# Attention 1's opening in another order, key blocks copied by DMA, FFN weight maxima two tiles later

## What was changed

In attention 1 every lag behind the weighing is shorter by one. GpSimd issues the gathers and additions of tiles 0 and 1 before it clears anything. The values move on VectorE from the front to step 5 (from other PSUM banks, since the rough score now uses theirs), and the first masks to steps 3 and 4. The masks are computed for batch 0 alone; for batches 1 to 3 GpSimd zeroes KD, and SyncE copies the diagonal blocks, one DMA for each of eight heads. Parameter loads are split between ScalarE's and SyncE's queues. In the expert stage the maxima, scales and roundings are two steps later.

```diff
@@ SyncE
-            run([(0, load)], {1: [load_params], 2: [load_late], 8: [turn_row], 9: [turn_weights]})
+            def copy_blocks(heads):
+                def body():
+                    sp.wait_ge(ps_["cleared"], B + 1)
+                    sp.wait_ge(ps_["high_done"], 3)
+                    sp.wait_ge(ps_["low_done"], 3)
+                    for h in heads:
+                        rows = slice(h * (D // H), (h + 1) * (D // H))
+                        sp.dma_start(KD[rows, 1:B, :, :, h * KEYS:(h + 1) * KEYS].rearrange("p b m n k -> p (b m n) k"),
+                                     pr["k16"][rows, 1:B, :, :, :].rearrange("p b m n k -> p (b m n) k")
+                                     ).then_inc(ps_["blocks"], 16)
+                return body
+            run([(0, load)], {3: [load_bv, load_late], 7: [copy_blocks(range(4))], 9: [copy_blocks(range(4, 8))],
+                              13: [turn_row], 14: [turn_weights]})
@@ TensorE
-                if i % TPB == 0:
-                    pe.wait_ge(ps_["hi_masked"], 2 * (b + 1))
                 if i == 0:
-                    pe.wait_ge(ps_["v_done"], 2 * B + 2)
+                    pe.wait_ge(ps_["hi_masked"], 2)
+                if i == TPB:
+                    pe.wait_ge(ps_["blocks"], 128)
-            run([(6, transpose_top), (4, transpose_x), (8, transpose_o), (5, query), (7, values), (5, rough), (8, project),
-                 (6, exact)])
+            run([(5, transpose_top), (3, transpose_x), (7, transpose_o), (4, query), (6, values), (4, rough), (7, project),
+                 (5, exact)])
@@ ScalarE
-            act.wait_ge(ps_["loaded"], 64)
+            act.dma_start(pr["wq"][:, :, :], d["wq1"]).then_inc(ps_["loaded"], 16)
+            act.dma_start(pr["mask"][:, :], d["mask16"]).then_inc(ps_["loaded"], 16)
+            act.dma_start(pr["bqrow"][:, :], d["bqrow"]).then_inc(ps_["loaded"], 16)
+            act.wait_ge(ps_["loaded"], 48)
@@ GpSimd
+            def zero(b):
+                def body():
+                    nc.gpsimd.memset(KD[:, b, :, :, :].rearrange("p m k c -> p (m k c)").bitcast(F32), 0.0
+                                     ).then_inc(ps_["cleared"], 1)
+                return body
-            run([(0, gather), (1, add_shared), (4, add_bo), (9, power(mv2, rstd2, stats_out, rstd_out, xn4_done)),
-                 (2, power(mv, rstd, stats_in, rstd_in, xn_done))],
-                {4: [mask_low(0)], 11: [mask_low(1)], 19: [mask_low(2)], 27: [mask_low(3)]})
+            gather(0, 0)
+            add_shared(0, 0)
+            gather(1, 1)
+            add_shared(1, 1)
+            clear()
+            power_in(0, 0)
+            gather(2, 0)
+            add_shared(2, 0)
+            power_in(1, 1)
+            mask_low(0)()
+            gather(3, 1)
+            run([(0, gather), (1, add_shared), (2, power_in), (8, power(mv2, rstd2, stats_out, rstd_out, xn4_done)),
+                 (4, add_bo)],
+                {4: [zero(1)], 5: [zero(2)], 6: [zero(3)]},
+                {gather: 4, add_shared: 3, power_in: 2})
@@ VectorE
-                {1: [masks_first], 14: [sigmoid], 10: [mask_high(1)], 18: [mask_high(2)], 26: [mask_high(3)]})
+                {3: [masks_first], 4: [mask_high(0)], 5: [values_first], 14: [sigmoid]})
@@ expert stage
-        PEELED = 12
+        PEELED = 14
-                          SHARED + 10: round_gate_up(0), SHARED + 11: round_gate_up(1), SHARED + 12: round_down})
+                          SHARED + 12: round_gate_up(0), SHARED + 13: round_gate_up(1), SHARED + 14: round_down})
-                          SHARED + 5: maxima(0), SHARED + 6: maxima(1), SHARED + 7: maxima_down, SHARED + 8: scales,
-                          SHARED + 9: inverses})
+                          SHARED + 7: maxima(0), SHARED + 8: maxima(1), SHARED + 9: maxima_down, SHARED + 10: scales,
+                          SHARED + 11: inverses})
```

More of the change, by code:

```diff
@@ L1053, in prepare_second @@
         "bqrow": sb("bqrow", [P, D]), "bq16": sb("bq16", [P, D], F16), "bv": sb("bv", [P, D]),
-        "k32": sb("k32", [P, DC, B * KEYS]), "k16": sb("k16", [P, 2, DC, B * KEYS], F16),
+        "k32": sb("k32", [P, DC, B * KEYS]), "k16": sb("k16", [P, B, DC, 2, KEYS], F16),
     }
-    names = ("kv_ready high_done low_done hi_masked lo_masked cleared v_done loaded late_loaded "
+    names = ("kv_ready blocks high_done low_done hi_masked lo_masked cleared v_done loaded late_loaded "
              "w_turned row_ready sig_ready")
@@ L1115, in attention_second, with v_of, run @@
          bo_added, x_out, stats_out, rstd_out, shift_out, xn4_done) = (sem(n) for n in names.split())
+        def v_of(b):
+            return (psO, psW)[b // 2][:, b % 2 * D:(b % 2 + 1) * D]
         block = ctx.enter_context(nc.Block())
-        def run(stages, extra=None):
+        def run(stages, extra=None, done=None):
+            done = done or {}
             for t in range(NT + max(lag for lag, _ in stages)):
@@ L1124, in run @@
                 for lag, body in stages:
-                    if 0 <= t - lag < NT:
+                    if done.get(body, 0) <= t - lag < NT:
                         body(t - lag, (t - lag) % 2)
@@ L1129, in _, with load_bv @@
         def _(sp):
[L1130 to L1134, removed]
+            def load_bv():
+                sp.dma_start(pr["bv"][:, :], d["bv1"]).then_inc(ps_["late_loaded"], 16)
             def load(i, par):
@@ L1152, in turn_row @@
                 sp.dma_start(drow[:, :], d["dsc"][0:1, :].to_broadcast([P, D])).then_inc(ps_["row_ready"], 16)
-            run([(0, load)], {1: [load_params], 2: [load_late], 8: [turn_row], 9: [turn_weights]})
+            run([(0, load)], {3: [load_bv, load_late], 7: [copy_blocks(range(4))], 9: [copy_blocks(range(4, 8))],
+                              13: [turn_row], 14: [turn_weights]})
+            sp.wait_ge(ps_["blocks"], 128)
             sp.wait_ge(ps_["row_ready"], 16)
@@ L1166, in _ @@
                 for m in range(DC):
-                    last = nc.tensor.matmul(psS[:, b * D:(b + 1) * D], ctx2[:, m, b, :], wv[:, m, :],
+                    last = nc.tensor.matmul(v_of(b), ctx2[:, m, b, :], wv[:, m, :],
                                             start=m == 0, stop=m == DC - 1)
@@ L1229, in exact @@
                     pe.wait_ge(ps_["low_done"], 2)
-                    pe.wait_ge(ps_["late_loaded"], 48)
-                if i % TPB == 0:
-                    pe.wait_ge(ps_["lo_masked"], 2 * (b + 1))
+                    pe.wait_ge(ps_["late_loaded"], 64)
+                if i == 0:
+                    pe.wait_ge(ps_["lo_masked"], 2)
                 pe.wait_ge(q_lo, i + 1)
@@ L1247, in values @@
                 b = i // TPB
+                if i == 0:
+                    pe.wait_ge(ps_["v_done"], 2 * B + 2)
                 pe.wait_ge(exp_done, i + 1)
@@ L1275, in _ @@
             act.wait_ge(ps_["low_done"], 2)
-            nc.scalar.activation(pr["k16"][:, 0, :, :], pr["k32"][:, :, :], ACT.Copy).then_inc(ps_["high_done"], 1)
+            nc.scalar.activation(pr["k16"][:, :, :, 0, :], pr["k32"][:, :, :].rearrange("p m (b k) -> p b m k", k=KEYS),
+                                 ACT.Copy).then_inc(ps_["high_done"], 1)
             def sigmoid():
@@ L1331, in exps @@
                 nc.scalar.activation(pT[:, par, :], psE[:, :], ACT.Exp, scale=UNSCALE).then_inc(exp_done, 1)
-            run([(7, exps), (6, copy_top), (4, x_high), (3, minus_mean(nmean, rstd, shift, rstd_in, shift_in, xn_done)),
-                 (8, o_copy), (10, minus_mean(nmean2, rstd2, shift2, rstd_out, shift_out, xn4_done)), (5, q_high),
-                 (3, normal_x), (10, normal_out)],
+            run([(6, exps), (5, copy_top), (3, x_high), (2, minus_mean(nmean, rstd, shift, rstd_in, shift_in, xn_done)),
+                 (7, o_copy), (9, minus_mean(nmean2, rstd2, shift2, rstd_out, shift_out, xn4_done)), (4, q_high),
+                 (2, normal_x), (9, normal_out)],
                 {13: [sigmoid]})
@@ L1338, in _, with clear @@
         def _(pool):
-            nc.gpsimd.memset(top[:, :, :], 0.0).then_inc(ps_["cleared"], 1)
-            nc.gpsimd.memset(VD[:, :, :, :], 0.0).then_inc(ps_["cleared"], 1)
+            def clear():
+                nc.gpsimd.memset(top[:, :, :], 0.0).then_inc(ps_["cleared"], 1)
+                nc.gpsimd.memset(VD[:, :, :, :], 0.0).then_inc(ps_["cleared"], 1)
             def mask_low(b):
@@ L1345, in body @@
                     for m in range(DC):
-                        src = pr["k16"][:, 1, m, b * KEYS:(b + 1) * KEYS].unsqueeze(1).to_broadcast([P, 8, KEYS])
+                        src = pr["k16"][:, b, m, 1, :].unsqueeze(1).to_broadcast([P, 8, KEYS])
                         nc.gpsimd.tensor_tensor(KD[:, b, m, 1, :].rearrange("p (h k) -> p h k", k=KEYS), src,
@@ L1369, in add_bo @@
                 if i == 0:
-                    pool.wait_ge(ps_["late_loaded"], 48)
+                    pool.wait_ge(ps_["late_loaded"], 64)
                 pool.wait_ge(xn_done, i + 1)
```

(40 more changed lines are left out.)

## The program it belongs to

```python
x = x + xattn0(layernorm(x), ctx)      # 8 heads, 256 features, swishmax
x = x + moe_ffn(layernorm(x))          # 8 experts, top 2, and a shared one
x = x + xattn1(layernorm(x), ctx, ctx) # 16 heads of 16 features, softmax over 64 keys
x = x + quantised_ffn(layernorm(x))    # int8 fake quantisation, inner width 704
# x: (4, 1024, 256), ctx: (4, 64, 256), float32
```

## Where the time went without the edit

| | |
|---|---|
| median of 3 runs | 1178.45 us (1175.54 to 1182.92) |
| the profiled execution | 1177.07 us, span 1175.3 us |
| busy: PE, DVE, ACT, POOL | 1062.8, 787.0, 571.1, 447.3 us |
| attention 1 | from about 811 to 1056 us |
| granted clock, 823.7 to 837.6 us | 0.50 |
| PE busy, 900 to 1030 us | 124.70 of 130 us |

### Profiler output for the unedited kernel

How to read it: one execution, slowest core, us unless ns; L and a number is a source line. 1 busy time by engine, 2 the same in 40 slices (tenths; PEclk the granted TensorE clock), 3 DMA queues, 4 the chain that set the end, 5 groups by cost and what they waited for, 6 DMA issues and landing times. The chain is left out here.

```text
span 1175.3 us, 28508 instructions
## 1 busy us (share of the span) xinstructions
PE 1062.8 (90%) x9308; PEld 887.0 (75%) x9309; DVE 787.0 (67%) x1891; ACT 571.1 (49%) x1328; POOL 447.3 (38%) x555
## 2 busy tenths in 40 slices
PE   5789998889999989999999999997499999995957
PEld 4556776678888878888888888886389898982324
DVE  4788997588777546555445554453688889855858
ACT  4467776467766323533323333321245454535974
POOL 2458887138880000100000000002776767514656
PEclk9899999899999999999999999999599999997979
DMA  5169965248873442122211222123342222100004
GB/s 197 51 211 301 287 187 160 101 134 228 231 224 90 111 113 64 44 55 55 54 45 45 54 54 54 50 62 117 94 120 84 78 86 78 42 2 1 1 1 143
DMA packets 141533, 120.62 MB, mean 103 GB/s; under 512 B 73312, under 2 KB 129888, under 8 KB 141296
## 3 DMA queue, kind: packets, MB, share of 16 engines
q1 hardware_dynamic: 133104, 95.53, 29.1%
q0 software_dynamic: 7600, 22.20, 6.0%
q10 hardware_dynamic: 720, 1.47, 0.3%
HBM read 56.90 MB, written 46.73 MB: 88 GB/s over the span
## 5 line engine op out<-in xcount | busy, mean ns | idle before, releaser
L1820 ACT ACTIVATE e_h<-e_psH,e_b 128x256 f32<-128x256 f32 x440 | 184.1, 471 | 326.1 <-PE e_psH L1777 232.9
L1777 PE MATMUL e_psH<-eT,W_all 128*128 128x256 f16 x2640 | 303.6, 276 | 10.0 <-ACT e_h L1820 6.6
L1793 PE MATMUL e_psY<-W_all,e_h 128*128 (+1 forms) x2640 | 297.0, 273 | 0.0
L1777 PEld LDWEIGHTS e_psH<-eT,W_all 128*128 (+1 forms) x2640 | 260.7, 99 | 44.3 <-issue 7.8
L1793 PEld LDWEIGHTS e_psY<-W_all,e_h 128*128 128x128 f16 x2640 | 258.3, 98 | 29.9
L1950 DVE TENSOR_TENSOR e_h<-e_h 128x512 f16<-128x512 f32 x220 | 152.9, 695 | 7.6
L1948 DVE CAST e_h<-e_h 128x512 f16<-128x512 f32 x220 | 95.4, 434 | 78.7 <-ACT e_h L1820 75.0
L1959 DVE SCALAR_TENSOR_TENSOR e_y_out<-e_psY,e_b 128x256 f32<-128x256 f32 x110 | 41.4, 418 | 124.7 <-PE e_psY L1793 124.6
L1339 POOL MEMSET a_top<- 128x256 f32 x1 | 0.3, 311 | 313.7 <-POOLq L1523 313.7
L1357 POOL DMA_INDIRECT a_y_exp<-y_dram,pos x64 | 62.4, 976 | 59.1 <-DVE xall L1442 48.9
L1331 ACT ACTIVATE a_pT<-a_psE 128x1024 f32<-128x1024 f32 x32 | 32.8, 1025 | 101.3 <-PE a_psE L1243 101.3
(11 more groups left out here) (227 smaller groups left out, 1825.9 us busy)
## 6 DMA issues: line engine op xcount, KB each, us to landing
y_dram<-e_y_out SPq DMA_DIRECT2D x55, 256.0 KB, 2.3
xs_dram<-zero SPq DMA_DIRECT2D x32, 312.0 KB
stage<-in_w SPq DMA_DIRECT2D x18, 512.0 KB, 3.9
W_all<-in_w SPq DMA_DIRECT2D x16, 512.0 KB, 5.6
a_x_in<-in_x SPq DMA_DIRECT2D x32, 128.0 KB, 2.9
a_x_res<-in_x SPq DMA_DIRECT2D x32, 128.0 KB, 2.9
x_dram<-a_x_out SPq DMA_DIRECT2D x32, 128.0 KB, 3.7
xs_dram<-a_xs SPq DMA_DIRECT2D x32, 128.0 KB, 2.9
```

The lines of the kernel that those rows point to most:

```text
L1777: last = nc.tensor.matmul(psH[u][:, k * SLOT:(k + 1) * SLOT], flatW[:, bass.ds(e * 4096 + ((m * 2 + wh) * 1024 + f * P), P)], xT[:, four, ...
L1793: last = nc.tensor.matmul(psY[par][:, r * D:(r + 1) * D], h16[:, par, hh, f * SLOT + r * P:f * SLOT + (r + 1) * P], flatW[:, bass.ds(e * 4 ...
L1820: nc.scalar.activation(h32[:, u % 2, k * SLOT:(k + 1) * SLOT], psH[u][:, k * SLOT:(k + 1) * SLOT], ACT.Relu, bias=b1[:, bass.ds(e * FC + 2 ...
```

## Timing with the edit

The edit cost 7.1% of the run time.

| | before | changed |
|---|---|---|
| median | 1178.68 us (1175.54 to 1182.92, 4 runs) | 1260.77 us (1259.43 to 1262.97, 4 runs) |
| ratio | | 1.0705, 95% interval 1.0679 to 1.0731 |
| profiled execution, span | 1177.07, 1175.3 us | 1259.43, 1257.6 us |
| first rough score starts | 841.3 us | 830.2 us |
| last rough score starts | 1041.4 us | 1124.9 us |

What follows compares the result with a forecast made beforehand. The prediction took PE as the limit of attention 1's steady part, latency in its opening and one PE stall in the expert stage; gains of 11 - 1 + 4.5 + 4.5 = 19 us gave 1159 us, range 1152 to 1170.

Steps and rivals of the forecast that it cites:

- Nothing is taken off PE's own work: Steady part of attention 1: TensorE (PE) is the limit and its own work stays the same, so no gain there.
- The opening: Start of attention 1: tile 0 weighed earlier, first rough score near 830 us, 11 us earlier; zeroing KD gives 1 back.
- The batch starts: Attention 1, batches 1 to 3: copied blocks spare GpSimd's low mask and PE's idling for row maxima, 4 to 5 us.
- The experts: Expert stage: weights land before VectorE asks, the 3.19 us stall goes and the next matmul group shortens, about 4.5 us together.
- The copies as the way to a slower kernel: Eight block copies hold SyncE's queue or land late, costing two tile times (13 us): about 1187 us; slower chance 0.03.

## Afterwards

### Why the prediction was wrong

The forecast was 1159 us (range 1152 to 1170), the measured time 1260.77 us. The main cause is one thing that the forecast did not price: shortening all lags by one while the weighing kept its own took away the step between VectorE's weighing and ScalarE's use of its result. With those lags put back and all else of the change kept, the kernel took 1161.58 us, so that the other terms of the forecast gave 15 us where 19 stood in the sum; with the shorter lags alone on the kernel before, it took 1296.46 us (one run) against 1176.53.

- **"Nothing is taken off PE's own work", so its steady part stays.** This is the step that failed. It took a busy PE (124.70 of 130 us) as a limit that the new order would keep. PE's sequence is indeed unchanged, but its period went from 6.45 to 9.51 us per tile, since a ring of in-order engines needs longer: weighing, two gather issues, addition, power, shift, ScalarE's copy of the transposed output, VectorE's work from the low part of x over the row maxima to the next weighing. The diff shows before any run that the two lags become equal (2 and 2), so that the result must travel VectorE, GpSimd, ScalarE inside one step. The trace of the changed kernel gives the size: 4.5 us from the end of a weighing (1012.73) to VectorE's use of the copy (1017.26), 4.5 us of VectorE's own work to the next weighing, and 0.5 us for that. This is more than the 6.3 us per tile at which PE is the limit. Before, the power of a tile was done 0.4 us ahead of the shift that needs it (948.30 against 948.73), so even there little slack was left. With only ScalarE's two copies moved in front of the shifts the time was 1156.79 us at the same short lags, and PE was busy 100.00 us from 900 to 1000 us; with only GpSimd's power moved in front of its gathers it was 1194.69 us. Either cut shortens the same ring.
- **The opening, 11 us earlier at the first rough score, 1 us given back.** The forecast had the first rough score near 830 us from the opening alone. It did start at 830.2 us instead of 841.3, but by luck: 5.3 us of that came from the experts, which stood in the sum as a term of their own. From PE's first matmul of the stage to the first rough score it was 30.1 us before and 24.3 us in the changed kernel, 24.2 with the lags put back: the opening alone is worth 5.8 us where 10 stood in the sum. The weighing of tile 0 moved further than forecast (to 811.75 us from 823.73, where about 818.5 was named), but the way from there to the rough score did not get shorter: 18.5 us against 17.6. PE waited 7.26 us before the first rough score, because ScalarE's shift, waiting for GpSimd, stood ahead of the queries; with ScalarE's two copies moved ahead of the shifts it waited 0.56 us and started at 823.8 us.
- **The batch starts, 4 to 5 us.** With the lags put back, the stretch from first to last rough score took 194.0 us against 200.1 before, 6.1 us less, and PE waited 2.8 us for row maxima from 832 us on, against 8.1 in all before. The mechanism was right and the term somewhat small: before, the five tile steps around the three batch starts took 7.88, 6.92, 8.07, 6.94 and 8.04 us, 6.5 us over five of the usual 6.26, and such steps are gone where the blocks are copied. The row on which it rests agrees with the Trainium skill, page "SBUF — State Buffer", section "Who interferes with whom": a VectorE instruction with two SBUF inputs is held by a GpSimd instruction that reads SBUF. Here the weighing took 2.28 us beside the 2.26 us of the low mask and 0.48 us elsewhere.
- **The experts, 4.5 us.** In place of 15.28 us (430.67 to 445.95) the tile at the maxima took 10.48 us, 4.8 us less, and attention 1 began 5.3 us earlier (4.7 us with the lags put back). Right.
- **The copies as the way to a slower kernel** (a held queue or late landing). The eight copies of the diagonal blocks cost nothing that can be seen: with them and the old lags the kernel is 1.2% faster than before. The loss came from elsewhere and was, at 82 us, six times the 13 us named for two lost tile times.

The lower clock (0.84 from 900 to 1000 us) follows from the order: with ScalarE's two copies moved ahead, it is 1.00 there. It then adds to the loss. A tile step of the changed kernel at full clock (948.53 to 957.98 us, granted 1.00) took 9.45 us between rough scores; the step before it, at 0.71, took 10.18, and the four steps from 1046.74 to 1087.27 us, at 0.83 and 0.84, took 10.05 to 10.17. In these the rough score's two matmuls take 1.01 to 1.03 us instead of 0.6 and the output product 1.91 us instead of 1.03, and VectorE waits for both: 0.48 us for the product. So the ring alone is 9.45 us, and by these rows the low clock costs 0.6 to 0.7 us more in such a step. The Trainium skill, page "Perfetto Trace Analysis", section "Optimization Strategy", says that where the same gap repeats on the engine that should be saturated, buffers may be too few. The gap did repeat here (1.0 to 3.1 us before each rough score from 917 to 1097 us), but an order was the cause: it went with the buffers untouched.

### What to carry to other kernels

Lags in a software pipeline are slack between engines, not only latency at the ends: shortening them saves once and can cost in every step. Before changing one, write down for each result the step in which it is made and the step in which it is used; where the two become the same, follow the result through the in-order lists of all engines it crosses and add up the ring, with everything that stands in front of it, against the period of the limiting engine. And where a wait must be, put what others need in this step ahead of it: moving two instructions on ScalarE was worth 104 us, while the wait itself stayed at about 2.9 us a tile. With that order the short lags do pay: 1156.79 us against 1161.58 with the old lags and the old order.

### What the runs showed of the hardware

Masks on GpSimd, which read SBUF, stretched VectorE's weighing in the opening too: beside 2.66 us of mask its two instructions took 1.37 and 1.26 us instead of 0.48 each. The zeroing of KD by GpSimd (a memset of 128x1024 float32, 0.94 us) did not: in the kernel with ScalarE's order altered a weighing instruction at 836.27 us lies wholly inside the memset that starts at 835.89 us, and took 0.48 us. The copies of the blocks held SyncE's queue 0.60 to 1.01 us each in the changed kernel, 3.10 us for the first four, and with the old lags no wait of PE from 832 us on is one for them.
